# Attention of a one-core transformer block: from a loop over pairs of heads to one straight program

## The chip, the core and the metric

One core of a Trainium2 chip runs the whole block in one launch. The metric is the device time of that launch in microseconds. The engines are PE (matmuls; PEld is its weight load), DVE, ACT, POOL and SP; each runs its own list of instructions in order, and semaphores order them against each other. SP computes nothing here: it issues DMAs.

## What is computed

A layer norm, causal attention with 16 heads of 32 (4096 tokens, width 512, a linear bias by distance), and a mixture of experts beside it, all added to x:

```python
scores = jnp.einsum('bhqd,bhkd->bhqk', q, k) / jnp.sqrt(jnp.float32(hd))
scores = scores + (bias + causal)[None]
attn = jax.nn.softmax(scores, axis=-1)
out = jnp.einsum('bhqk,bhkd->bhqd', attn, v)
...
xn = _layernorm(x, axis=-1)
x = x + attention(xn) + ffn(xn)   # ffn: 4 of 32 experts and a shared one
```

## The kernel before

Six stages follow each other: projection, routing, the shared expert, attention (lines 523 to 971), the 32 experts, output. The change is in attention and in what the last two do with the softmax sums.

Attention goes over units: a unit is a head and a block of 512 queries, eight to a head. q and k of two heads stand in SBUF as rows (three rows of parts, a bias row pair, ones, and in q two rows for the negated row maxima). For each unit two passes over the keys run:

- Maxima. PE multiplies 128 queries by up to 512 keys into one of three banks `at_ps_a` (L905; on the diagonal a mask is added, L909), DVE reduces the bank to a maximum per query (L796). When the unit is through, DVE negates and joins them (L802). A *turn* brings them into a row: PE transposes (L915), DVE splits the row into a high and a low part (L809, L811), SP writes both into q by DMA (L852). The turn takes one of the three banks too.
- Scores. PE multiplies 128 keys (a key tile, kt) by the unit's 512 queries into one of three banks `at_ps_b` (L924; mask L928), maxima included, ACT takes the exponential (L729). Two key tiles are a *pair*; POOL adds the two exponentials of a pair (L765). A *burst* takes up to four pairs: PE multiplies them by v into `at_ps_o` (L946) and their sums by ones into `at_ps_s` (L952). After a unit's last burst ACT copies both banks (L736, L738: the step "out"), PE folds the four column groups of the copy into 32 rows in one of the `at_ps_a` banks (L964: the step "comb"), DVE copies that out (L817) and SP stores it in four DMAs (L865). The sums go out as four partial rows (L858).

The order is made by `attention_plan`: one list of steps for 16 units (two heads) that each engine walks through. Scores set its pace; maxima of the unit four ahead are put between them, by share (`done > n_max * ...`) or when a unit's turn is due (`TURN_LEAD` pairs before its first score). A turn comes after `TURN_LAG` maxima of the next unit, a burst when `BEHIND` pairs of the following window have been scored. The list runs in a hardware loop of seven turns (`Fori(0, ITS)`) and once more without loop; `numbered` gives each maximum, turn and fold its bank. All maxima of the first four units come ahead of the loop (`before`).

A head's q, k, bias rows and v come in eight DMAs over all 4096 columns (L840 to L846), when the last "out" of the head two before has freed the buffer (`head_done`). ACT's copies wait for the stores of the block two before:

```python
act.wait_ge(z_stored[u % 2], it * Z_STORE * NB + Z_STORE * (u // 2) + Z_STORE)
act.activation(o_sb[:, u % 2], ps_o[:, :], ACT.Copy).then_inc(o_free, 1)
```

The expert stage (L1336) loads the partial sums, adds them and takes the reciprocal on DVE (L1602 to L1607), and at its end SP stores the inverses and loads them as rows (L1436, L1438). The output stage (L1663) goes over 8 blocks of 512 tokens, 4 rows of tiles (k) in each: PE spreads the inverses over the rows of a head (L1847), DVE multiplies attention by them (L1792), ACT rounds to a high part (L1748), DVE takes the low part (L1782), PE multiplies by wo (12 matmuls, L1863) and adds the base by an identity matmul (L1866), DVE adds four gathered expert rows (L1818). POOL gathers those rows (L1722), ACT stores the block (L1759) and loads the base (L1740), SP loads the attention (L1708).

## Time and profile before

| | |
|---|---|
| device time, median of 3 runs | 4468.61 us (4468.34 to 4482.43) |
| profiled execution | 4471.12 us, its span 4469.3 us |
| mean granted clock of PE | 0.949 of 2.4 GHz |
| busy share PE / DVE / ACT / POOL | 88% / 57% / 37% / 49% |
| DMA | 369.22 MB, mean 83 GB/s |
| instruction queues of the DMA (q8, q14) | 2.95 MB and 1.65 MB |

The page cuts the span into 40 equal slices of 112 us. Each digit is the busy share in tenths; PEclk is the granted clock. Attention is in slices 12 to 33, the experts behind it up to the 38th.

```profile
PE   5995599999888998898899988988989987888787
PEclk9998799999979999999999999999999998999988
DMA  5575211111021011101110110111011006665487
```

An idle engine costs nothing unless the end waits for it. Idle time that the profile puts down to another engine's instruction has ended when that instruction ended; "issue" is time in which nothing that the profile shows was waited for. A row of a timeline that ends in x8 stands for eight instructions on end.

### The profile page before, as it was taken

The page shows a single profiled execution, that of the slowest core. Times are in us where ns is not written, and L with a number is a line of the kernel's source. Part 1 is how long each engine was busy: PE and PEld are TensorE (multiplying, and loading weights), DVE is VectorE, ACT ScalarE, POOL GpSimd, SP SyncE. Part 2 cuts the span into 40 slices and gives each one's busy share as a digit, 9 for nine tenths or more (in the row PEclk, how much of TensorE's full clock was granted, in tenths as well). Part 3 has the DMA queues.
Part 4 walks back from the last instruction along what each step waited for, and adds up shares of the span by engine and source line. Part 5 has one row for each costly group of instructions (what it writes and reads, how often), then busy time and mean ns, then how long its engine had stood idle before and what let it go on. Part 6 is the DMA issues. An engine that isn't in the chain of part 4 may idle for free. (4 is left out here: it accounts for less than half of the span.)

```text
span 4469.3 us, 75350 instructions
## 1 busy us (share of the span) xinstructions
PE 3933.3 (88%) x22091; PEld 2459.9 (55%) x22116; DVE 2528.0 (57%) x4395; ACT 1673.4 (37%) x3115; POOL 2172.4 (49%) x1979
## 2 busy tenths in 40 slices
PE   5995599999888998898899988988989987888787
PEld 4774488888744444444444444444444437877644
DVE  6766422222275655565566555655656636777666
ACT  1112000000035555555555555555555543433310
POOL 4434455000035655565555555655555655555465
PEclk9998799999979999999999999999999998999988
DMA  5575211111021011101110110111011006665487
GB/s 183 215 259 207 64 38 67 48 38 38 28 64 39 5 40 39 38 6 39 40 36 8 40 39 8 36 39 39 5 39 39 6 6 210 201 199 190 146 287 235
DMA packets 197182, 369.22 MB, mean 83 GB/s; under 512 B 40448, under 2 KB 107264, under 8 KB 191616
## 3 DMA queue, kind: packets, MB, share of 16 engines
q1 hardware_dynamic: 160224, 284.11, 20.7%
q0 software_dynamic: 19456, 50.42, 3.7%
q10 hardware_dynamic: 17120, 30.09, 2.1%
q8 instruction: 180, 2.95, 0.3%
q14 instruction: 202, 1.65, 0.1%
HBM read 245.16 MB, written 119.37 MB: 82 GB/s over the span
## 5 line engine op out<-in xcount | busy, mean ns | idle before, releaser
L765 POOL TENSOR_TENSOR at_both<-at_ex 128x512 f32<-128x512 f32 x1120 | 1349.9, 1233 | 1095.2 <-ACT at_ex L729 1092.4
L796 DVE TENSOR_REDUCE at_part_max<-at_ps_a 128x1 f32<-128x512 f32 (+3 forms) x2304 | 1338.6, 637 | 574.0 <-PE at_ps_a L905 430.9
L729 ACT ACTIVATE at_ex<-at_ps_b 128x512 f32<-128x512 f32 (+1 forms) x2304 | 1173.0, 597 | 716.5 <-PE at_ps_b L924 498.4
L924 PE MATMUL at_ps_b<-at_q,at_k 100*128 100x512 f32 (+1 forms) x2304 | 985.2, 430 | 101.7 <-ACT at_ex L729 74.1
L905 PE MATMUL at_ps_a<-at_k,at_q 98*128 98x512 f32 (+3 forms) x2304 | 971.2, 425 | 36.9 <-DMA at_k<-scratch_alibi_s 26.4
L924 PEld LDWEIGHTS at_ps_b<-at_q,at_k 100*128 100x128 f32 x2304 | 450.3, 196 | 396.9 <-issue 207.3
L946 PE MATMUL at_ps_o<-at_ex,at_v 128*32 128x512 f32 (+1 forms) x4608 | 576.8, 596 | 60.5 <-POOL at_both L765 56.9
L905 PEld LDWEIGHTS at_ps_a<-at_k,at_q 98*128 98x128 f32 x2304 | 455.5, 198 | 174.0 <-DVE at_part_max L796 99.2
L1305 PE MATMUL sh_ps_h<-sh_fT,kept_shared_in 128*128 128x512 f32 x2112 | 495.0, 391 | 23.8 <-DMA sh_fT<-scratch_fT_part 23.8
L1305 PEld LDWEIGHTS sh_ps_h<-sh_fT,kept_shared_in 128*128 128x128 f32 x2112 | 398.1, 189 | 107.2 <-DMA sh_fT<-scratch_fT_part 24.7
L1257 DVE TENSOR_TENSOR sh_hid<-sh_ps_h,sh_gate 128x512 f32<-128x512 f32 x88 | 60.9, 692 | 538.9 <-ACT sh_gate L1238 538.9
L952 PE MATMUL at_ps_s<-at_both,at_ones 128*32 128x512 f32 x2240 | 341.9, 582 | 0.0
L1238 ACT ACTIVATE sh_gate<-sh_ps_h 128x512 f32<-128x512 f32 x88 | 52.7, 598 | 666.3 <-PE sh_ps_h L1305 666.3
L946 PEld LDWEIGHTS at_ps_o<-at_ex,at_v 128*32 128x32 f32 x4608 | 120.8, 111 | 311.6 <-issue 205.0
L1641 PE MATMUL ex_ps_h<-ex_xT,ex_w_in 128*128 128x256 f32 (+1 forms) x2304 | 282.2, 283 | 6.9 <-POOL ex_w_in L1464 5.6
L1641 PEld LDWEIGHTS ex_ps_h<-ex_xT,ex_w_in 128*128 128x128 f32 (+1 forms) x2304 | 281.2, 182 | 10.6 <-issue 6.0
L1464 POOL TENSOR_TENSOR ex_w_in<-ex_raw_in,ex_w_in 128x1408 fp32r<-128x1408 f32 x64 | 205.4, 3227 | 162.8 <-DVE ex_w_in L1556 162.8
L817 DVE COPY at_z<-at_ps_a 128x128 f32<-128x128 f32 x128 | 37.3, 291 | 384.0 <-PE at_ps_a L964 384.0
L1317 PE MATMUL sh_ps_y<-kept_shared_out,sh_hid_part 128*128 128x512 f32 x1056 | 253.7, 389 | 0.0
L1653 PE MATMUL ex_ps_y<-ex_w_out,ex_hid_part 128*128 128x512 f32 (+1 forms) x576 | 165.1, 436 | 67.3 <-DVE ex_hid_part L1592 67.3
L1317 PEld LDWEIGHTS sh_ps_y<-kept_shared_out,sh_hid_part 128*128 128x128 f32 x1056 | 198.3, 188 | 41.3 <-DVE sh_hid_part L1263 0.3
L749 POOL MEMSET at_q<- 4x4096 f32 x1 | 3.5, 3506 | 435.9 <-POOLq L1178 435.9
(170 smaller groups left out, 3940.8 us busy)
## 6 DMA issues: line engine op xcount, KB each, us to landing
at_q<-scratch_q_part SPq DMA_DIRECT2D x48, 512.0 KB
at_k<-scratch_k_part SPq DMA_DIRECT2D x48, 512.0 KB
ex_raw_in<-in_w_gate SPq DMA_DIRECT2D x32, 704.0 KB, 4.4
ex_raw_in<-in_w_up SPq DMA_DIRECT2D x32, 704.0 KB, 6.3
scratch_fT_part<-pr_fT SPq DMA_DIRECT2D x8, 2048.0 KB, 17.8
scratch_q_part<-pr_qk_part SPq DMA_DIRECT2D x16, 1024.0 KB, 5.3
scratch_k_part<-pr_qk_part SPq DMA_DIRECT2D x16, 1024.0 KB, 8.6
sh_fT<-scratch_fT_part SPq DMA_DIRECT2D x8, 2048.0 KB, 8.7
```

Source lines behind the costliest of these rows:

```text
L729: act.activation(ex[:, pair % P_SLOTS, b % 2, c0:], ps_b[b % 3][:, c0:], ACT.Exp).then_inc(b_free, 1)
L765: pool.tensor_tensor(both[:, s, c0:], ex[:, s, 0, c0:], ex[:, s, 1, c0:], ALU.add).then_inc(both_done, 1)
L796: dve.reduce_max(part_max[:, i % TB, k0 // MAXW:k0 // MAXW + 1], ps_a[slot][:, 0:width], AX.X).then_inc(a_free, 1)
L905: mm = pe.matmul(bank[:, 0:width], q[g][0:R_MAX, i * P:(i + 1) * P], k[g][0:R_MAX, k0:k0 + width], start=True, stop=not diagonal)
L924: mm = pe.matmul(ps_b[b % 3][:, c0:], k[g][0:R_ALL, kt * P:(kt + 1) * P], q[g][0:R_ALL, j * BLK + c0:(j + 1) * BLK], start=True, stop=r < 0)
L946: pe.matmul(ps_o[y * HD:(y + 1) * HD, c0:], v[g][:, kt, :], ex[:, s, kt % 2, c0:], start=kt < TB, stop=kt >= TB * j)
L952: mm = pe.matmul(ps_s[y * HD:(y + 1) * HD, c0:], ones[:, :], both[:, s, c0:], start=p < TB, stop=p >= 2 * j + 2 - TB)
L1305: mm = pe.matmul(ps_h[n % 2][:, g], w_in[:, j, g, c, f * P:(f + 1) * P], fT[:, s, i, c], start=c == 0 and x == 0, stop=c == KC - 1 and x == 2)
L1317: mm = pe.matmul(ps_y[:, k], hid_part[:, n % 2, i, k * P:(k + 1) * P], w_out[:, j, f], start=f == 0 and x == 0, stop=f == FC - 1 and x == 2)
L1464: pool.tensor_tensor(w_in[:, i, 1, g], raw_in[:, i, g], as_f32(w_in[:, i, 0, g]), ALU.subtract).then_inc(in_lo, 1)
L1641: mm = pe.matmul(ps_h[n % 2][0:FP[f], g], w_in[:, i, b, g, c, f * P:f * P + FP[f]], xT[:, a, c], start=c == 0 and m == 0, stop=c == KC - 1 ...
L1653: mm = pe.matmul(ps_y[:, s], hid_part[0:FP[f], a, f, s * P:(s + 1) * P], w_out[0:FP[f], i, b, f], start=f == 0 and m == 0, stop=f == FC - ...
```

## The change

1. Attention is one straight list of steps for all 128 units. There is no loop, no `numbered`, and no steps that belong to the turn before. Each engine walks the whole list once, with constants in its waits. The pace of maxima is 2 for each pair of scores; in the last eighth they are spread so that they end ahead of the last unit. `TURN_LAG` is 5, `BEHIND` is 3, and a burst comes exactly `BEHIND` pairs after its window, whatever unit those belong to.
2. q, k, the bias rows and v come in pieces of 512 columns, eight DMAs each, every piece with its own count (`loaded[h % 2][c % 2]`). The 16 pieces of the first two heads stand at the head of the list, ahead of all turns. For later heads a piece stands after every second burst, from the head's last "out" on; SP waits for that burst (`v_done`) and for the piece two before.
3. `s_sb` is folded with `o_sb` (four more matmuls into the same bank), DVE takes the reciprocal of the folded sums and multiplies. `att_sum` and `att_inv`, their stores and loads, DVE's sums in the expert stage, and the spread matmuls and products of the output stage are gone.
4. ACT's copies wait for the fold of the unit two before (`a_done`) in place of the stores. `neg_max` has two buffers. DVE's step "comb" keeps the wait for the stores of the unit two before.

```diff
-TURN_LAG = 3
+TURN_LAG = 5
-BEHIND = 2
+BEHIND = 3
+N_U = H * NB
...
     ahead = 1 + stream.index(("turn", WRAP - 1))
-    before = [("load", 0, 0)] + stream[:ahead]
+    plan = [("load", h, c) for h in range(2) for c in range(NB)] + stream[:ahead]
     queue = stream[ahead:]
-    queue += [(s[0], s[1] + n_u, *s[2:]) for s in stream[:ahead]]
...
+    final = N_P // 8
+    rate = sum(s[0] == "max" for s in stream) / N_P
...
+        at = pair + 0.5 * half
+        target = rate * at
+        if at > N_P - final:
+            before = rate * (N_P - final)
+            target = before + (n_max - before) * (at - N_P + final) / (final - 2 * NB - TURN_LEAD)
         while queue:
-            if done > n_max * (pair + 0.5 * half) / (N_P - AHEAD) and not due:
+            if done > target and starts[queue[0][1]] - TURN_LEAD > pair:
                 break
...
+        if loads and n_v % 2:
+            plan.append(("load", *loads.pop(0), n_v))
...
-            if len(windows) > 1 and windows[-1][3] == min(BEHIND, GROUP):
+            if windows[0][1] + windows[0][3] + BEHIND == pair:
                 burst()
```

ACT, DVE, SP and PE in attention:

```diff
-                            act.wait_ge(z_stored[u % 2], it * Z_STORE * NB + Z_STORE * (u // 2) + Z_STORE)
-                            act.activation(o_sb[:, u % 2], ps_o[:, :], ACT.Copy).then_inc(o_free, 1)
-                            act.wait_ge(s_stored[u % 2], it * 16 * NB + 16 * (u // 2) + 16)
-                            act.activation(s_sb[:, u % 2], ps_s[:, :], ACT.Copy).then_inc(o_free, 1)
...
+                        if u >= 2:
+                            act.wait_ge(a_done, numbers["comb", u - 2] + 1)
+                        act.activation(o_sb[:, u % 2], ps_o[:, :], ACT.Copy).then_inc(o_free, 1)
+                        act.activation(s_sb[:, u % 2], ps_s[:, :], ACT.Copy).then_inc(o_free, 1)
...
+                    if step[0] == "comb":
+                        _, u = step
+                        a = numbers[step]
+                        dve.wait_ge(a_done, a + 1)
+                        dve.reciprocal(inv[:, u % 2], ps_a[a % A_SLOTS][:, P:2 * P]).then_inc(inv_done, 1)
+                        dve.wait_ge(inv_done, u + 1)
+                        if u >= 2:
+                            dve.wait_ge(z_stored[u % 2], 16 * TB * (u // 2))
+                        dve.tensor_tensor(z_sb[:, u % 2], ps_a[a % A_SLOTS][:, 0:P], inv[:, u % 2],
+                                          ALU.mult).then_inc(a_free, 1)
...
+                def load(h, c):
+                    g, cols = h % 2, slice(c * BLK, (c + 1) * BLK)
+                    if h >= 2 and c == 0:
+
+                        sp.wait_ge(head_done, h - 1)
+                    if c >= 2:
+
+                        wait_piece(sp, h, c - 2)
+                    done = loaded[g][c % 2]
+                    rows = slice(h * HD, (h + 1) * HD)
+                    for dst, src, order in ((q[g], "q_part", (0, 1, 0)), (k[g], "k_part", (0, 0, 1))):
+                        for r, part in enumerate(order):
+                            sp.dma_start(as_f32(dst[r * HD:(r + 1) * HD, cols]), t[src][part, rows, cols]).then_inc(done, 16)
+                    if h < 2 and c == 0:
+
+                        sp.wait_ge(ones_dve, 2 + h)
+                    sp.dma_start(as_f32(k[g][3 * HD:3 * HD + 2, cols]), t["alibi_s"][h, :, cols]).then_inc(done, 16)
+                    sp.dma_start(v[g][:, c * TB:(c + 1) * TB, :].rearrange("p t d -> p (t d)"),
+                                 t["v"][h, :, c * TB * HD:(c + 1) * TB * HD]).then_inc(done, 16)
+
+                for step in plan:
+                    if step[0] == "load":
+                        if len(step) > 3:
+
+                            sp.wait_ge(v_done, step[3] + 1)
+                        load(step[1], step[2])
...
+                        if kt == 0:
+
+                            pe.wait_ge(row_loaded[u % 2], 32 * (u // 2 + 1))
...
+                        pe.wait_ge(o_free, 2 * u + 2)
+                        wait_slot(pe, a)
+                        bank = ps_a[a % A_SLOTS]
+                        for n, src in enumerate((o_sb, s_sb)):
                             for y in range(TB):
-                                mm = pe.matmul(bank[y * HD:(y + 1) * HD, 0:P], fold[:, :], o_sb[:, u % 2, y * P:(y + 1) * P],
-                                               start=True, stop=True)
+                                mm = pe.matmul(bank[y * HD:(y + 1) * HD, n * P:(n + 1) * P], fold[:, :],
+                                               src[:, u % 2, y * P:(y + 1) * P], start=True, stop=True)
```

The expert and the output stage:

```diff
-                dve.wait_ge(sums_loaded, 16 * TB)
-                for part in range(1, TB):
-                    dve.wait_ge(sums_added, part - 1)
-                    dve.tensor_tensor(sums[:, 0], sums[:, 0], sums[:, part], ALU.add).then_inc(sums_added, 1)
-                dve.wait_ge(sums_added, TB - 1)
-                dve.reciprocal(inv[:, :, :], sums[:, 0]).then_inc(inv_made, 1)
...
-                sp.wait_ge(inv_made, 17)
-                sp.dma_start(inv_rows[:, :], t["att_inv"]).then_inc(inv_made, 16)
...
+                    act.wait_ge(att_loaded[i], 16 * it + 16)
                     for c in range(KC):
-                        act.wait_ge(z_made, b * KC + c + 2 * KC + 1)
 
                         act.wait_ge(o_done, b * TB + TB)
-                        act.activation(z_part[:, i, 0, c], z[:, c % 2], ACT.Copy).then_inc(z_hi, 1)
+                        act.activation(z_part[:, i, 0, c], att[:, i, c], ACT.Copy).then_inc(z_hi, 1)
...
-                            if more:
-                                normal(it + i, 1 - i, k)
...
-                            if i == 0 or not last:
-                                inverses(it + i, 1 - i, k)
```

## Rows read from the trace of the kernel before

**Rows 1.** Attention stretches: us; busy PE, PEld, DVE, ACT, POOL; clock, DMA share, GB/s.

```profile
1600.00:1900.00 300.00, 272.44 (x1680) 131.97 (x1681) 179.46 (x348) 162.74 (x320) 167.03 (x139) 0.96 0.14 30
3400.00:3640.00 240.00, 230.38 (x1453) 113.91 (x1455) 151.17 (x290) 139.27 (x276) 147.43 (x123) 0.99 0.08 19
```

**Rows 2.** Waits of PE: line, releaser, us in total, times, longest.

```profile
PE at_ps_b L924 <- ACT at_ex L729: 74.1, 27, 10.6
PE at_ps_o L946 <- POOL at_both L765: 56.9, 93, 2.3
PE at_ps_b L924 <- issue: 21.8, 6, 3.9
PE at_ps_a L915 <- DVE at_neg_max L802: 18.3, 16, 1.2
```

**Rows 3.** Timeline, second head of a turn: start, us, instruction, [idle before].

```profile
1720.76 1.33 SPq L840 DMA_DIRECT2D at_q<-scratch_q_part  x3
1724.50 0.36 SPq L846 DMA_DIRECT2D at_v<-scratch_v  x1
1725.12 2.91 SPq L865 DMA_DIRECT2D scratch_att_v<-at_z  x4
1741.57 0.60 ACT L736 ACTIVATE at_o<-at_ps_o 128x512 f32<-128x512 f32 x1 [13.39 <-DMA scratch_att_v<-at_z]
1743.20 0.80 PE L924 MATMUL at_ps_b<-at_q,at_k 100*128 100x512 f32 x1 [10.58 <-ACT at_ex L729]
```

**Rows 4.** Timeline of PE, end of the loop's first turn.

```profile
1563.29 3.63 PE L946 MATMUL at_ps_o<-at_ex,at_v 128*32 128x512 f32 x16 [2.34 <-POOL at_both L765]
1573.36 0.79 PE L924 MATMUL at_ps_b<-at_q,at_k 100*128 100x512 f32 x1 [3.51 <-issue]
```

**Rows 5.** Stretches at the low clock around the two events.

```profile
1562.10:1568.90 6.80, 5.33 (x24) 1.16 (x24) 0.00 (x0) 0.20 (x1) 1.13 (x2) 0.50 0.01 3
1572.40:1579.20 6.80, 5.84 (x15) 3.60 (x17) 2.82 (x5) 3.83 (x6) 0.00 (x0) 0.50 0.40 95
1736.20:1749.80 13.60, 6.60 (x24) 3.57 (x28) 3.52 (x7) 5.02 (x10) 4.51 (x4) 0.50 0.25 55
```

**Rows 6.** Groups by line: busy us, mean ns, idle before.

```profile
L964 PE MATMUL at_ps_a<-at_o,at_fold 128*32 128x128 f32 x1024 | 51.9, 273 | 6.4 <-ACT at_o L736 6.4
L817 DVE COPY at_z<-at_ps_a 128x128 f32<-128x128 f32 x128 | 37.3, 291 | 384.0 <-PE at_ps_a L964 384.0
L1607 DVE RECIPROCAL ex_inv<-ex_sums 128x512 f32<-128x512 f32 x1 | 3.4, 3352 | 0.0
```

**Rows 7.** A sum of waits, and the timeline of DVE.

```profile
PEld at_ps_a L905 <- DVE at_part_max L796: 99.2, 357, 0.6
1723.89 4.89 DVE L796 TENSOR_REDUCE at_part_max<-at_ps_a 128x1 f32<-128x512 f32 x8 [0.47 <-PE at_ps_a L905]
```

**Rows 8.** SP: timeline, and the table of issues (KB, us to landing).

```profile
1596.43 1.32 SPq L852 DMA_DIRECT2D at_q<-at_max_row  x2
scratch_att_v<-at_z SPq DMA_DIRECT2D x512, 16.0 KB, 1.4
```

**Rows 9.** Timeline of attention's start; the scores' line (first and last start).

```profile
1233.48 0.37 SPq L846 DMA_DIRECT2D at_v<-scratch_v  x1
1243.19 0.45 PE L905 MATMUL at_ps_a<-at_k,at_q 98*128 98x128 f32 x1 [26.38 <-DMA at_k<-scratch_alibi_s]
L924 PE MATMUL at_ps_b<-at_q,at_k x2304: 277/401/797, 1269.4 to 3670.8; 100*128 100x512 f32 x192
```

**Rows 10.** Output stage: timeline, stretch, group, chain.

```profile
4233.81 0.45 SPq L1436 DMA_DIRECT2D scratch_att_inv<-ex_inv  x1
4284.00:4311.00 27.00, 21.84 (x65) 13.13 (x65) 17.62 (x29) 2.52 (x4) 17.80 (x16) 0.88 0.82 283
L1847 PE MATMUL ou_ps_i<-kept_inv_rows,ou_spread 16*128 (+1 forms) x64 | 38.9, 696 | 16.2 <-DVE ou_spread L1777 11.8 <-DVE ou_z L1792 4.4
4291.58 2.94 PE ou_ps_z L1863 x12
```

More of the change, by code:

```diff
@@ L523 @@
 MAXW = 512
[L524 removed]
 WRAP = 4
 TURN_LEAD = 3
[L527 removed]
+TURN_LAG = 5
 GROUP = 4
[L529 removed]
+BEHIND = 3
 P_SLOTS = 8
 A_SLOTS = 3
+N_U = H * NB
 def first_column(j, kt):
     return 2 * P if j > 1 and kt >= TB * j + 2 else 0
[L539 to L547 removed]
 def attention_plan():
[L552 to L553 removed]
+    stream, turn, since = [], None, 0
+    for u in range(N_U):
         j = u % NB
[L555 removed]
         for i in range(TB * j, TB * j + TB):
@@ L594, in attention_plan @@
     b = pair = n_v = 0
-    windows, outs, combs = [], [], []
+    windows, outs, combs, loads = [], [], [], []
     burst_of = {}
@@ L614, in out @@
             combs.append(step[1])
-            if step[1] == NB - 1:
-                plan.append(("load", 0, 1))
-    for u in range(n_u):
-        pairs = 2 * (u % NB) + 2
-        for p in range(pairs):
+            if step[1] % NB == NB - 1 and step[1] // NB + 2 < H:
+                loads.extend((step[1] // NB + 2, c) for c in range(NB))
+    for u in range(N_U):
+        for p in range(2 * (u % NB) + 2):
             for half in range(2):
@@ L631, in attention_plan @@
             pair += 1
-            if len(windows) > 1 and windows[-1][3] == min(BEHIND, GROUP):
+            if windows[0][1] + windows[0][3] + BEHIND == pair:
                 burst()
     while windows:
-        maxima(pair, 0)
         burst()
-        pair += GROUP
-    maxima(2 * pair, 0)
-    out()
+        out()
     plan.append(("comb", combs.pop(0)))
-    assert not combs and pair >= N_P
-    last = [s for s in plan if s[1] < n_u and s != ("load", 0, 1)]
-    before, n_before = numbered(before, 0)
-    plan, N_A = numbered(plan, n_before)
-    last, _ = numbered(last, n_before)
-    return before, plan, last, N_A, b, N_P, n_v, burst_of
+    assert not combs and not loads and not queue and pair == N_P
+    numbers, n = {}, 0
+    for step in plan:
+        if step[0] in ("max", "turn", "comb"):
+            numbers[step] = n
+            n += 1
+    return plan, numbers, burst_of
 def attention_phase(nc, t, kept):
     ctx, sb, ps, sem = open_scope(nc)
-    before, plan, last_plan, N_A, N_B, N_P, N_V, burst_of = attention_plan()
-    N_U = 2 * NB
+    plan, numbers, burst_of = attention_plan()
     R_MAX = 3 * HD + 2
     R_ALL = R_MAX + 2
+    LOADS = 16 * 8
     with ctx:
@@ L742, in _ @@
-                with act.Fori(0, ITS) as it:
-                    work(it, plan)
-                work(ITS, last_plan)
+                for step in plan:
+                    if step[0] == "score":
+                        _, u, b, kt, c0 = step
+                        pair = b // 2
+                        act.wait_ge(b_done, b + 1)
+                        if b % 2 == 0:
+                            wait_taken(act, pair)
+                        act.activation(ex[:, pair % P_SLOTS, b % 2, c0:], ps_b[b % 3][:, c0:],
+                                       ACT.Exp).then_inc(b_free, 1)
+                    if step[0] == "out":
+                        _, u, n_v = step
+                        act.wait_ge(v_done, n_v + 1)
+                        if u >= 2:
+                            act.wait_ge(a_done, numbers["comb", u - 2] + 1)
+                        act.activation(o_sb[:, u % 2], ps_o[:, :], ACT.Copy).then_inc(o_free, 1)
+                        act.activation(s_sb[:, u % 2], ps_s[:, :], ACT.Copy).then_inc(o_free, 1)
+                        if u % NB == NB - 1:
+                            act.sem_inc(head_done, 1)
@@ L1417, in _ @@
                 sp.dma_start(raw_wo[:, :, :], t["wo"].rearrange("(c p) n -> p c n", p=P)).then_inc(wo_loaded, 16)
-                with nc.allow_non_contiguous_dma(reason="256 KB, once"):
-                    for part in range(TB):
-                        sp.dma_start(sums[:, part], t["att_sum"][:, part].rearrange("h (p j) -> p h j", p=P)).then_inc(sums_loaded, 16)
                 def work(it, last):
```

422 lines of the change are left out of this document (150 added, 272 removed).

## The prediction

> **What bounds the kernel now.** I read the page first (engine shares and the 40 slices) to see that attention, from 1243 to 3678 us, is more than half of the span and that PE is its busiest engine. Then the stretches: a normal 300 us of attention has 272.44 us of PE work at a granted clock of 0.96, while DVE, ACT and POOL are each busy for 60% or less, and the last stretch, which no turn of the loop interrupts, has 230.38 us in 240 us at 0.99 [rows 1]. So PE is the bound, and what can be won in attention is PE's idle time and the time it works at the low clock. The waits of PE, summed over the whole span, say what ends that idle time: 74.1 us in 27 waits of the scores for ACT, 56.9 us in 93 waits of the bursts for POOL, 21.8 us in which nothing that the profile shows was waited for, 18.3 us for the row maxima [rows 2].
>
> The timeline then shows what "for ACT" means. Once in each of the first seven turns of the loop, where the second head of the turn begins, SP issues the whole next head in 512 KB pieces (1720.76 to 1724.86), behind these the four small stores of the finished block (1725.12). ACT's copy of a later block waits for those stores and sits idle for 13.39 us; the exponentials are queued behind that copy, and PE idles for 10.58 us [rows 3]. At the end of each turn the maxima run out, the last burst waits 2.34 us for POOL and, after the jump back, PE waits another 3.51 us [rows 4]. After both events the clock is at its lower level (0.50 of 2.4 GHz) and PE works 5.33, 5.84 and 6.60 us in those stretches at half pace [rows 5].
>
> **The change part by part.** The sum is made against the profiled execution (4471.1 us; its span is 4469.3).
>
> *The copy's wait.* ACT's copies now wait for a fold on PE, not for stores, and a head arrives in eight pieces. The stall goes: 10.58 us of idle and at most 6.60/2 = 3.3 us of slow clock, so 10.6 to 13.9 us. I take 12, seven times: -84 us (-74 to -97).
>
> *The loop's end.* Straight code has no jump and no running dry. Per turn 2.34 + 3.51 us [rows 4], some 2 us of smaller waits beside them (one is in the 18.3 us [rows 2]), and (5.33 + 5.84)/2 = 5.6 us of slow clock [rows 5]: 7.7 to 13.3 us. I take 10, seven times: -70 us (-54 to -93).
>
> *Later bursts.* Of the 56.9 us for POOL, 8 x 2.34 = 19 us stand at ends of turns; the other 38 us are 85 waits of about half a microsecond. A burst that comes one pair (two scores and two maxima) later covers them. PE is next in line: -35 us (-20 to -38). The turn that followed its maxima at once is spaced now; half of the 18.3 us stood at ends of turns: -8 us.
>
> *The fold of the sums.* PE folds s_sb too. The present fold is 1024 matmuls in 51.9 us [rows 6], so up to 0.4 us per block and, by its concurrent column groups, about 0.22 us more per block: 128 x 0.22 = 28 us. DVE's step behind it grows: today a copy of 291 ns [rows 6]; then a reciprocal of 128x128 and a multiplication. No row shows that reciprocal; 128x512 took 3352 ns [rows 6], a quarter is 838 ns, and with a start cost I estimate 0.95 us; the multiplication as the copy, 0.3 us. DVE holds the bank of the fold 1.25 us and not 0.29, 0.96 us longer. Maxima are queued behind it on DVE, and PE has three banks only. Is there slack? DVE does 8 maxima in 4.89 us, 0.61 each, PE makes one beside each score in about 0.49 (12 matmuls of that size in 2.94 us [rows 10]), and the weight load ahead of a maximum already waits for DVE 357 times [rows 7]. Between two bursts of four pairs PE has to see the fold and five maxima off DVE before it can issue the eighth. With 0.29 us that is 0.15 + 0.29 + 5 x 0.61 = 3.5 us against 3.6 us of PE's own work: just even. With 1.25 us it is late by what was added, less what DVE now idles before the first maximum (0.47 us in [rows 7], less behind other folds). I put fold and wait together at 0.7 us per block: 128 x 0.7 = +90 us. If DVE's time were hidden it would be +28; without any slack 1.2 us per block, +154.
>
> *Pieces against turns.* In the new order the turn of the last unit of a head stands 2.5 pairs ahead of that unit's first score and no burst between them (3 pairs and a four-pair burst of about 3 us before). The lead on PE falls from about 6 us to 4 x 0.49 plus masks, some 2.6 us. The row's way takes: transpose, two DVE steps, SP's two issues 1.32 us, landing 1.4 us after the last if it behaves as the small stores do [rows 8]. That alone is about 3.1 us. And in 14 heads a piece stands ahead of it on SP: eight issues, 4.1 us by the present load [rows 3], let go only when the burst ahead has ended. SP is free 4.1 us after the burst, the row lands about 6.4 us after it, the score wants it at 3.7: PE waits 2.7 us, behind it the maxima and the next burst. The nearest row for what such a gap does to the clock is the 2.34 us wait, after which 5.33 us ran at half pace [rows 4, 5]; I add 1.7 us. 14 x 4.4 = +62 us (0 if the lead suffices, +110 if row and clock cost most).
>
> *The start.* SP issues 16 pieces, 128 DMAs, before the first turn's rows. Today the only load ahead is out by 1233.9 and the first score is at 1269.4 [rows 9]. One piece costs SP 3.8 us or so; from 1233.9, when the first is out, 15 x 3.8 = 57 us bring the first row to 1291. DVE may not overwrite its row buffer for the third unit before the first row has landed, so 11 maxima of 0.61 us are left, and the first score comes at about 1301: +32 us (+20 to +40).
>
> The Trainium skill speaks against such pieces: its page "DMA: Bandwidth & Descriptors", section "Bandwidth", asks for 1 MB per DMA and gives 138 GB/s for one of 64 KB. By that figure the two heads' 7.2 MB take an estimated 52 us, less than SP's 57 us of issues, so it would move the start only if the transfers of a piece did not overlap; that is a rival, below.
>
> *After attention.* The three additions and the reciprocal of 3352 ns [rows 6] stood on DVE between two experts: -4 us (0 to -6). At the end of the experts a store and a load of the inverses, from 4233.81, stood ahead of the output stage [rows 10], and its first matmuls waited for inverses and a product: about -6 us (0 to -9). In the output stage PE loses the spread matmuls (38.9 us in all, 4.9 us per block), which are on its chain, and DVE the product. A block takes a little under 27 us; the DMA engines are 82% busy in one, so 22 us is the floor [rows 10]. The output's store and the next load of the base are then late next; I take 24, seven times: -19 us (-10 to -33).
>
> **Sum:** -84 - 70 - 35 - 8 + 90 + 62 + 32 - 4 - 6 - 19 = -42 us: 4429 us in a profiled run. That run stood 2.5 us above the median of the runs, so I forecast 4427 us. About 13 us (0.3%) is what a measurement can tell from no change.
>
> **The rivals.** *The new waits are hidden* (windows behind folds have slack, rows come in time): only the 28 us of PE work stay of the 90, and the 62 fall away: -166 us, 4303 us. For it: DVE is 60% busy. Against: the 357 waits of the weight load. Chance 0.20.
> *Slower: DVE sets the pace behind every fold*. The place is the window between the fold and the next burst; the price the full 1.2 us per block, +154 in place of +90: +22 us, 4491 us. It decides from (90 + 42)/128 = 1.03 us per block on. For it: half of the maxima's windows are just even now. Against: every head has diagonal maxima of 128 to 384 columns, which take DVE less. Chance 0.18.
> *Pieces run one by one*. If the eight DMAs of a piece each cost the 1.4 us to land in series, 16 pieces take 179 us and not 57: +122 on top, 4549 us. Against: eight DMAs of 3.6 MB in all, the last issued at 1233.48, had landed by 1243.19 [rows 9], so they overlap. Chance 0.04. By the 0.95 us that the Trainium skill's page "DMA: Bandwidth & Descriptors" has for a DMA of 64 KB in "Bandwidth", this case would come to an estimated 4492 us.
> *The stall is not removed*. DVE's product still waits for the stores of two blocks ago, and SP can be late with them behind pieces: 84 us stay, 4511 us. Against: each piece is an eighth and is issued once in two bursts. Chance 0.04.
>
> **How the numbers follow.** The forecast's own case (4385 to 4465 us) has 0.48; something between the cases 0.06. Range 4295 to 4500: it takes in the hidden case and the slower one, and leaves out the last two and tails. Faster by over 0.3%: 0.20 and most of the forecast's case, 0.66; within 0.3%: 0.13; slower: 0.21.
>
> **What would show it.** Right: no copy of ACT over 2 us late for a store; no gap of 3.5 us with nothing waited for; DVE reciprocals near 0.95 us and, behind them, maxima of PE waiting for DVE; one wait of PE per head for a row at the last unit, near 2.7 us, with the clock low behind it; first score near 1301; blocks of the output stage near 24 us. Wrong: if the time per head stays under 135 us, the folds are hidden; if the waits for rows are absent, the lead was enough.

## The result, and the profile after

The changed kernel takes 4359.09 us (median, 4354.2 to 4363.4), the kernel before, run beside it, 4473.52 us. The ratio is 0.9742 with a 95% interval of 0.972 to 0.9764. The forecast was 4427 us. Between the two profiled runs the difference is 110.5 us (4471.12 to 4360.57), where the sum said 42.

The page of the changed kernel, its 40 slices (of 109 us each):

```profile
span 4358.8 us, 66326 instructions
PE   5996499999949999999999999999999997888867
PEclk9998799999969999999999999999999998999988
DMA  5666211111020000101010101010101005565678
```

PE is at nine tenths or more in every slice from the 13th to the 33rd; before, 12 of the 22 attention slices stood at eight. The stretch from the first score to the last, in the form of [rows 1], before and after:

```profile
1269.40:3670.80 2401.40, 2204.84 (x13644) 1065.78 (x13667) 1428.45 (x2765) 1305.09 (x2563) 1348.01 (x1118) 0.96 0.13 29
1295.70:3602.90 2307.20, 2243.21 (x14651) 1081.03 (x14682) 1528.92 (x2892) 1324.91 (x2556) 1354.76 (x1119) 0.99 0.09 27
```

PE is busy for 97% of it at a granted clock of 0.99. Before it was busy for 92%, at 0.96.

What PE's time was can be split further, by going through the stretches whose granted clock is 0.50 as [rows 5] do, all of them between the first and the last score. I take half of the work done there as lost to the low clock (an estimate, as in [rows 5]).

| us, first to last score | idle | PE's work at the low clock | lost by it | the rest |
|---|---|---|---|---|
| before | 196.6 | 113.3 in 24 stretches | 56.7 | 2148.1 |
| after | 64.0 | 54.8 in 11 | 27.4 | 2215.9 |

So 133 us of idle time and 29 us of slow clock are gone, and 68 us of other time have come, for the fold.

The waits of PE, in the form of [rows 2]:

```profile
PE at_ps_b L887 <- DMA at_q<-at_max_row: 33.4, 19, 2.5
PE at_ps_a L865 <- DVE at_max_row L789: 31.4, 1, 31.4
PE at_ps_a L865 <- DVE at_part_max L772: 18.4, 75, 0.4
PE at_ps_b L887 <- ACT at_ex L722: 1.4, 4, 0.8
PE at_ps_o L907 <- POOL at_both L750: 1.4, 1, 1.4
```

All four rows of [rows 2] are down to 1.4 us or less, or gone: 74.1 us for ACT and 56.9 us for POOL are 1.4 each, 18.3 us for the row maxima are 1.1, and 21.8 us of "issue" are away. New are 33.4 us in which scores wait for a row of maxima, and 31.4 us once, at the start. DVE's new step, and the scores' line, which answers to [rows 9]:

```profile
L795 DVE RECIPROCAL at_inv<-at_ps_a 128x128 f32<-128x128 f32 x128 | 122.5, 957 | 300.9 <-PE at_ps_a L928 300.9
L887 PE MATMUL at_ps_b<-at_q,at_k x2304: 277/400/792, 1295.7 to 3602.9; 100*128 100x512 f32 x192
```

So the 110.5 us split at four points, read from the first and last starts of the lines of scores and of expert matmuls. The first score comes 26.2 us later (1295.7, was 1269.4). From the first score to the last it takes 2307.3 us, was 2401.3: -94.0. From there to the last matmul of the experts 559.6 us, was 561.2: -1.6. From that matmul (4162.5 us, was 4231.9) to the end 196.3 us, was 237.3: -41.0.

The start, on SP. The 16 pieces are followed by the first rows (seven issues that wait for each other):

```profile
1223.72 1.29 SPq L816 DMA_DIRECT2D at_q<-scratch_q_part  x3
...
1285.58 0.35 SPq L821 DMA_DIRECT2D at_v<-scratch_v  x1
1286.04 11.19 SPq L837 DMA_DIRECT2D at_q<-at_max_row  x7
```

A row that comes late, on DVE, SP and PE, as one of 19:

```profile
2121.70 0.28 DVE L789 TENSOR_TENSOR at_max_row<-at_ps_a,at_max_row 4x128 fp32r<-4x128 f32 x1
2122.36 0.35 SPq L821 DMA_DIRECT2D at_v<-scratch_v  x1
2122.75 6.00 SPq L837 DMA_DIRECT2D at_q<-at_max_row  x4
2125.05 0.79 PE L887 MATMUL at_ps_b<-at_q,at_k 100*128 100x512 f32 x1 [1.95 <-DMA at_q<-at_max_row]
```

The row is ready on DVE at 2121.98, SP is busy with a piece until 2122.71, and the score starts 2.3 us after the row's issue. PE idles for 1.95 us. The stretch around it (columns as in [rows 1]):

```profile
2124.20:2131.00 6.80, 5.95 (x26) 2.42 (x30) 1.66 (x4) 1.19 (x2) 1.36 (x2) 0.50 0.00 1
```

5.95 us of work at 1.2 GHz, so 3 us lost beside 2 us of idle time. Such a stretch stands at 10 of the 19 waits; at others of the same length, such as 1.95 us at 1838.74, the clock stays up.

The output stage: a block of it, and the chain that ended last with the starts of two blocks.

```profile
4201.00:4223.00 22.00, 17.01 (x56) 12.01 (x55) 14.34 (x20) 2.19 (x4) 17.12 (x17) 0.88 0.95 338
```

```profile
4200.67 5.48 PE ou_ps_z L1764 x12
4223.52 4.51 PE ou_ps_z L1764 x12
4245.15 5.48 PE ou_ps_z L1764 x12
```

From the first block's start (4178.94) to the eighth's (4333.26) it is 154.3 us, 22.0 us per block. Before it was 185.2 us (4258.43 to 4443.62), 26.5 per block. The DMA share is 0.95 now, 0.82 in [rows 10]. The chain that ended last lies wholly in this stage. Its shares of the span, before and after, are these:

```profile
PE 3%; DVE 1%; DMA 0%; issue 0%; ACT 0%; DVEq 0%; ACTq 0%
DVE 2%; PE 1%; issue 1%; DMA 0%; DVEq 0%; ACTq 0%
```

Before, it went over PE's matmuls, the spread matmuls among them. Now a block's way is PE's first row of tiles (12 and 2 matmuls, 5.4 to 6.7 us), then DVE's 16 additions of gathered rows, 0.75 to 0.82 us each. No DMA stands in it between two blocks.

### The profile page after: what moved, and what is told of

It is laid out like the page before. It is cut to its first block and busy times, and to the rows that moved or that the text cites. A ratio compares the mean times of both kernels' runs of the same rounds, so it can differ in the third digit from the quotient of the medians.

```text
span 4358.8 us, 66326 instructions
## 1 busy us (share of the span) xinstructions
PE 3931.5 (90%) x23044; PEld 2466.8 (57%) x23076; DVE 2602.9 (60%) x4486; ACT 1691.8 (39%) x3109; POOL 2175.2 (50%) x1979
## 3 DMA queue, kind: packets, MB, share of 16 engines
q1 hardware_dynamic: 197680, 281.54, 19.1%
## 5 line engine op out<-in xcount | busy, mean ns | idle before, releaser
L750 POOL TENSOR_TENSOR at_both<-at_ex 128x512 f32<-128x512 f32 x1120 | 1355.5, 1234 | 1021.7 <-ACT at_ex L722 1019.2
L722 ACT ACTIVATE at_ex<-at_ps_b 128x512 f32<-128x512 f32 (+1 forms) x2304 | 1201.7, 596 | 799.8 <-PE at_ps_b L887 534.6
L865 PE MATMUL at_ps_a<-at_k,at_q 98*128 98x512 f32 (+3 forms) x2304 | 988.8, 431 | 75.2 <-DVE at_max_row L789 31.4
L887 PE MATMUL at_ps_b<-at_q,at_k 100*128 100x512 f32 (+1 forms) x2304 | 975.5, 425 | 42.7 <-DMA at_q<-at_max_row 33.4
L865 PEld LDWEIGHTS at_ps_a<-at_k,at_q 98*128 98x128 f32 x2304 | 445.7, 193 | 283.2 <-DVE at_part_max L772 144.3
L795 DVE RECIPROCAL at_inv<-at_ps_a 128x128 f32<-128x128 f32 x128 | 122.5, 957 | 300.9 <-PE at_ps_a L928 300.9
```

Of the source, the lines that this page charges most:

```text
L722: act.activation(ex[:, pair % P_SLOTS, b % 2, c0:], ps_b[b % 3][:, c0:], ACT.Exp).then_inc(b_free, 1)
L750: pool.tensor_tensor(both[:, s, c0:], ex[:, s, 0, c0:], ex[:, s, 1, c0:], ALU.add).then_inc(both_done, 1)
L865: mm = pe.matmul(bank[:, 0:width], q[g][0:R_MAX, i * P:(i + 1) * P], k[g][0:R_MAX, k0:k0 + width], start=True, stop=not diagonal)
L887: mm = pe.matmul(ps_b[b % 3][:, c0:], k[g][0:R_ALL, kt * P:(kt + 1) * P], q[g][0:R_ALL, j * BLK + c0:(j + 1) * BLK], start=True, stop=r < 0)
```

## The experiments

Each ran beside the kernel before on the same chip; that kernel's medians over the four rounds are 4469.75 to 4478.11 us. "Changed" is 4359 us. The 95% intervals of the ratios are 0.0015 to 0.0022 to either side, some 7 to 10 us; differences between two experiments are taken from medians and carry both.

**1. The fold without the division.**

```diff
-                        dve.reciprocal(inv[:, u % 2], ps_a[a % A_SLOTS][:, P:2 * P]).then_inc(inv_done, 1)
-                        dve.wait_ge(inv_done, u + 1)
...
-                        dve.tensor_tensor(z_sb[:, u % 2], ps_a[a % A_SLOTS][:, 0:P], inv[:, u % 2],
-                                          ALU.mult).then_inc(a_free, 1)
+                        dve.tensor_copy(z_sb[:, u % 2], ps_a[a % A_SLOTS][:, 0:P]).then_inc(a_free, 1)
```

> The changed kernel (4359 us), with a plain copy of the folded numerator on DVE in place of reciprocal and multiplication; PE still folds the sums, so the division is left out. Theory 1, that of the forecast: DVE's hold of the bank costs PE 0.48 us per block (0.7 less 0.22 for PE's own work), so this is 61 us faster, about 4298 us. Theory 2: the windows behind the folds have slack, as the 18 us in 75 waits of the maxima for DVE suggest; 5 to 20 us faster, 4340 to 4355 us, and the waits of the maxima's line for DVE go.

4306.95 us, ratio 0.9627: 52 us faster, 0.41 us per block. That is nearer to theory 1. Split as above, attention has 61 us less of idle time and other work (0.48 us per block, as forecast) but 37.0 us lost to the clock for 27.4. The waits that the weight load of the maxima has for DVE, the kind of [rows 7], fell to 101.2 us in 349 from 144.3 us in 475 in the changed kernel; PE's own row of waits (18.4 us) could not have told it:

```profile
PEld at_ps_a L862 <- DVE at_part_max L772: 101.2, 349, 0.9
```

**2. No fold of the sums at all.** The same, and

```diff
-                        for n, src in enumerate((o_sb, s_sb)):
+                        for n, src in enumerate((o_sb,)):
```

> As the copy alone, and PE does not fold the sums either (four matmuls per block fewer; ACT still copies them, the division is left out). Theory 1: 90 us faster than the changed kernel, 4269 us. Theory 2: PE's part alone, 28 us, and 5 to 20 us of DVE: 4311 to 4326 us. If the 0.4 us that the four matmuls stand for on the busy account (51.4 us in 1024) did not overlap with the others, PE's part would be up to 51 us.

4263.72 us, ratio 0.9533: 95 us below the changed kernel, where 90 was forecast. The step from run 1 is 43 us. That looks like most of the 51.4 us of busy time, but 15 us of it are slow clock (21.9 us lost, for 37.0); idle time and PE's other work fall by 28 us, the figure of the forecast. Why run 1 has more low-clock stretches stays open.

**3. A second reciprocal.**

```diff
+                        dve.reciprocal(inv2[:, u % 2], ps_a[a % A_SLOTS][:, P:2 * P]).then_inc(inv_done, 1)
-                        dve.wait_ge(inv_done, u + 1)
+                        dve.wait_ge(inv_done, 2 * u + 2)
```

> The changed kernel with a second reciprocal of the same sums into a second buffer, in series, so that DVE holds the bank for 0.96 us more (128 times); nothing else differs. Theory 1: no slack is left, so all of it shows: +123 us, 4482 us. Theory 2: slack of about 1 us per window is left, so it costs under 30 us; if slack is just used up by the first one, between +60 and +100 us.

4494.0 us, ratio 1.0051: +135 us, 1.05 us per block for 0.96 us of DVE, against 123 by theory 1. PE now waits for the bank itself:

```profile
PE at_ps_a L867 <- DVE at_z L801: 97.4, 126, 1.3
```

PE's idle time grows by 95 us, 0.74 us per block, and another 31 us are slow clock (58.4 us lost, for 27.4). So the second step finds little slack, where the first, with the multiplication, showed 0.41 us. The rival "slower" of the forecast stood one such step away.

**4. Bursts one pair earlier**, `BEHIND = 2` in place of 3.

> The changed kernel with bursts one pair earlier, as before the change (BEHIND 2). The forecast's term: the waits of the bursts for POOL come back, about half a microsecond at 85 bursts, so +35 us, 4394 us, and the waits of the bursts' line for POOL go from 1.4 to about 38 us. Rival: with the bursts earlier, other waits shrink by as much (the banks of the scores are free sooner), within 10 us of 4359.

4334.84 us, ratio 0.9692: 24 us faster, against both. The waits for POOL did come back, but the waits for rows are gone from the list:

```profile
PE at_ps_o L907 <- POOL at_both L750: 27.6, 55, 2.1
```

So a pair of delay bought 26 us of bursts and cost 33 us of rows, one or two in each head: with `BEHIND` 3 no burst stands between the last turn of a head and its score. In idle time that is 6 us in all (58.1 for 64.0). The rest of the gain is the clock: 4.9 us lost, for 27.4.

**5. The kernel before without its loop**, on each engine:

```diff
-                with pe.Fori(0, ITS) as it:
+                for it in range(ITS):
```

> The kernel before (4473 us), its list of steps for two heads written out eight times in a row on all five engines in place of the hardware loop; order, waits and loads as they were. What is taken away is the jump alone. Theory 1: PE's 3.51 us with nothing waited for and half of the slow clock behind it (2.9 us) go, seven times: 25 to 45 us faster, 4428 to 4448 us; the copy's stall of 10.6 us stays in every second head. Theory 2, from the heads' times (every second head took 26.3 us more than its neighbours and only 17 to 20 of it were costed): the jump cost more than PE's own wait, because the other engines start again as well: over 60 us faster.

4434.16 us, ratio 0.9909: -37 us, theory 1. The stall is where it was, and such a head (the sixth) has 26.4 us in its third unit against 13.6 in the head ahead of it:

```profile
ACT at_o L736 <- DMA scratch_att_v<-at_z: 87.1, 7, 13.2
```

**6. Whole heads, and 7. ACT's wait restored.** Eight DMAs for all columns (head 1 behind the first turns, later ones in place of a first piece); and in the second kernel also ACT's old wait.

```diff
-                loads.extend((step[1] // NB + 2, c) for c in range(NB))
+                loads.append((step[1] // NB + 2, 0))
...
-                    g, cols = h % 2, slice(c * BLK, (c + 1) * BLK)
+                    g, cols = h % 2, slice(0, S)
```

```diff
                             act.wait_ge(a_done, numbers["comb", u - 2] + 1)
+                            act.wait_ge(z_stored[u % 2], 16 * TB * (u // 2))
```

> The changed kernel (4359 us), with q, k, bias rows and v of a head in eight DMAs over all columns as before the change: head 0 at the start, head 1 behind the first four turns, later heads at the same place as the first piece. ACT's copy still waits for a fold. Without the 128 issues ahead of the first row the start is some 30 us shorter. Theory 1 (the swap of ACT's wait removed the stall): 4300 to 4335 us, no stall of 10 us in any head. Theory 2 (the pieces removed it, and the stores, late behind 3.6 MB, now stop DVE's product and with it the banks of the maxima): 14 heads by 5 to 10 us on top, 4380 to 4470 us.

> As whole_head, and ACT's copy of the block's numerator waits for the stores of the block two before as well, as it did before the change. Theory 1: the stall of 10.6 to 13.9 us per loaded head is back, 14 times, 150 to 190 us above whole_head. Theory 2: DVE's wait had it already, within 30 us of whole_head.

4314.22 and 4318.91 us (0.9643 and 0.9655). Neither has the stall: with large loads and the old wait, ACT waits for no store. Both of my causes for its end fall. Of the 45 and 40 us over the changed kernel 27 and 25 are the start (the first score is at 1268.5 and 1270.9); the other 18 and 15 lie between first and last score, 10 and 6 of them in the clock. And the second run's waits of PE, like the first's, still have the rows:

```profile
PE at_ps_b L887 <- DMA at_q<-at_max_row: 30.7, 30, 1.8
PE at_ps_a L865 <- DVE at_part_max L773: 18.5, 75, 0.4
```

30 waits with no pieces to stand ahead of them: the lead is too short by itself.

**8. and 9. The place of the load, in the kernel before.** The step of the load moved behind the fold and its stores; then one more burst later.

```diff
             if step[1] == NB - 1:
-                plan.append(("load", 0, 1))
+                late.append(("load", 0, 1))
...
             plan.append(("comb", combs.pop(0)))
+        while late:
+            plan.append(late.pop(0))
```

> The kernel before (4471 us) with one step moved: the load of the next head 0 stands behind the fold of the head's last block, and so behind that block's four stores on SP, where it stood ahead of them; eight DMAs of all columns, ACT's wait for the stores and the loop as they were. New theory (since the run whole_head_copy_waits had both the whole load and ACT's wait and no stall): the stall came of the order on SP's queue, the stores landing behind 3.6 MB; the stretch of 25.6 us in every second head falls to the 13.6 of its neighbour, seven times 12: 84 us faster, 4387 us, and no copy of ACT waits over 2 us for a store. The forecast's theory (the wait itself or the size of the load): within 10 us of 4471.

> The kernel before (4475 us), the load of the next head 0 one more burst later than in before_store_first (4422 us), so behind the stores of the head's last block and further from those of the next; everything else as before. Theory 1 (the stall is a matter of the load's place among the stores on SP's queue alone): the 33 us in which ACT's copy still waited for stores shrink to under 10, and the second half of the 84 us comes back: 4390 to 4400 us. Theory 2 (ACT's wait, or the size of the load, keeps a part): it only moves to a later block, 4415 to 4430 us.

4422.23 us (0.9879) and 4394.82 us (0.9828): 56 us faster in the first, where 84 were expected, and 75 in the second. SP in the first of them, to be held against [rows 3]: stores first, then the load.

```profile
1718.31 1.84 SPq L867 DMA_DIRECT2D scratch_att_v<-at_z  x4
1720.36 1.32 SPq L842 DMA_DIRECT2D at_q<-scratch_q_part  x3
```

```profile
ACT at_o L738 <- DMA scratch_att_v<-at_z: 33.1, 7, 5.2
```

The third unit fell from 25.6 to 13.2 us as foreseen, but the stores of the next block now stand behind the load and ACT waits up to 5.2 us for them: the fourth unit went from 14.2 to between 18.1 and 19.1. In the second run the load stands behind the next block's stores too. No copy waits for a store, and 75 us are gained with ACT's wait, large loads and loop all as before. The stall was the order of loads and stores on one queue. The changed kernel has the good order without my having meant it: its list puts a piece behind the burst and the fold, so SP has issued that block's stores first.

The Trainium skill, "DMA: Bandwidth & Descriptors", section "Queues, rings and completion order", says that on each DMA engine descriptors are consumed in ring order. Here the four small stores issued from 1725.12 behind eight loads held ACT until 1741.57 [rows 3], where such a store lands in 1.4 us [rows 8]; the trace agrees.

**10. All maxima, and so all turns, eight maxima earlier.**

```diff
-        target = rate * at
+        target = rate * at + 8
...
-            before = rate * (N_P - final)
+            before = rate * (N_P - final) + 8
```

> The changed kernel with all maxima, and with them the turns, eight maxima ahead of their old place in the list (four pairs); the same steps otherwise. Theory 1, that of the forecast: the lead of the last unit's turn was too short, so the 33 us of waits of the scores for a row go and most of the 51 us of low clock beside them (half pace, so some 20 us): 40 to 60 us faster, 4300 to 4320 us. Theory 2: the row is late because a piece stands ahead of it on SP wherever it comes, and the wait only moves: within 15 us of 4359.

4315.15 us, ratio 0.9647: 44 us faster, theory 1. The waits for rows are one of 0.9 us, attention has 31.0 us of idle time for 64.0 and loses 4.8 us to the clock for 27.4, and a head's time is 141.8 us in 13 of 15 cases, where the changed kernel has 143 to 147.

**11. Running dry without a jump.** Maxima of two heads spread over all pairs but the last two, and the bursts made up at the end of two heads.

```diff
+        part, local = divmod(at, 2 * NB * (NB + 1))
+        target = 2 * rate * NB * (NB + 1) * (part + min(1, local / (2 * NB * (NB + 1) - 2)))
...
+        while windows and u % (2 * NB) == 2 * NB - 1 and u < N_U - 1:
+            burst()
+            out()
```

> The changed kernel (4359 us), its straight list paced as the loop's was: within every two heads the maxima are spread over all pairs but the last two, and at the end of two heads all waiting bursts are made before the next score; no jump. It prices the part of the loop's end that is not the jump. By the forecast's step (70 us for ends of turns, of which the jump alone measured 37): +33 us, 4392 us (+20 to +50). By what is missing in the sum so far (some 36 us more gained than priced): +60 to +80 us, 4420 to 4440 us. Rival: the list without a loop hides it, within 10 us.

4342.98 us, ratio 0.9698: 16 us faster, which none of the three foresaw. POOL's waits are back at the ends (10.9 us in 8), but the quicker pace brings some turns earlier, and the rows cost 18.9 us in 14 waits, not 33.4. The run changes two things at once, so it prices neither.

**12. Start and lead.** As 10, with the first loads spread:

```diff
-    plan = [("load", h, c) for h in range(2) for c in range(NB)] + stream[:ahead]
+    plan = [("load", 0, c) for c in range(WRAP)]
+    for step in stream[:ahead]:
+        plan.append(step)
+        if step[0] == "turn":
+            plan.append(("load", 0, WRAP + step[1]))
...
-    windows, outs, combs, loads = [], [], [], []
+    windows, outs, combs, loads = [], [], [], [(1, c) for c in range(NB)]
```

> The changed kernel with all maxima eight earlier (as maxima_earlier, which was 44 us faster) and the first loads spread: four pieces of head 0, then one behind each of the first four turns, then head 1 behind every second burst. Theory 1: the first score comes at about 1269 as before the change and both gains add: 4359 - 44 - 26 = 4289 us. Theory 2: the late pieces stop maxima of the units 4 to 9, and only the lead's gain is left, 4315 us.

4281.72 us, ratio 0.9565. Both gains add; the first score comes at 1264.7:

```profile
L891 PE MATMUL at_ps_b<-at_q,at_k x2304: 277/400/775, 1264.7 to 3525.4; 100*128 100x512 f32 x192
```

**13. The division in small steps from a copy.**

```diff
+                    if pending and step[0] == "max":
+                        quarter(*pending.pop(0))
...
+                        dve.tensor_copy(folded[:, u % 2], ps_a[a % A_SLOTS][:, 0:2 * P]).then_inc(a_free, 1)
+                        pending = [(u, n) for n in range(PARTS + 1)]
```

> As start_and_lead, and DVE copies the folded bank out at once (128x256, about 0.45 us) and frees it; the reciprocal is made from the copy in four parts of 128x32, each ahead of a maximum, and the multiplication ahead of the fifth. Theory 1 (the 52 us between reciprocal and plain copy come of the bank held and of maxima queued behind one long step): 30 to 45 of them come back, 4245 to 4260 us. Theory 2 (DVE has no room in the windows, in one piece or in five): within 10 us of start_and_lead, or slower by the start costs of four more steps.

4353.13 us, ratio 0.9727: 71 us slower than 12. The groups of DVE say why:

```profile
L778 DVE RECIPROCAL at_inv<-at_folded 128x32 f32<-128x32 f32 x512 | 173.4, 340 | 23.3 <-PE at_ps_a L954 19.0
L784 DVE TENSOR_TENSOR at_z<-at_folded,at_inv 128x128 f32<-128x128 f32 x128 | 75.3, 588 | 0.1
L823 DVE COPY at_folded<-at_ps_a 128x256 f32<-128x256 f32 x128 | 54.3, 424 | 304.4 <-PE at_ps_a L954 304.4
```

Together 303.0 us, against 122.5 + 37.3 = 159.8 for reciprocal and multiplication of 12. DVE has little room behind the fold, so 143 us more of DVE cost 71 us, although the bank was free after 0.42 us. The four start costs are not all of it: the multiplication from SBUF took 38 us more than the one from PSUM (75.3 for 37.3), for a reason that is shown at the end.

**14. The fold ahead of the burst.**

```diff
+        while combs:
+            plan.append(("comb", combs.pop(0)))
         plan.append(("burst", u, n_v, first, p0, n))
-        while combs:
-            plan.append(("comb", combs.pop(0)))
```

> The changed kernel (4359 us) with the fold ahead of the burst and not behind it: PE folds, then makes the burst, about 3 us of work that needs nothing of DVE, while DVE divides. Theory 1 (the hold costs because maxima are next on PE and on DVE): most of the 52 us that the reciprocal costs and a part of PE's wait for the plain copy go, 40 to 60 us faster, 4300 to 4320 us. Theory 2 (DVE lacks time in the windows as such): within 15 us of 4359.

4328.41 us, ratio 0.9673: 31 us faster. The direction is theory 1's, the size falls short of its 40. PE waits a little ahead of the fold instead, 7.5 us in all. The larger part of what is missing is the clock: the waits for rows are still there, and 45.3 us are lost behind them for 27.4, in a kernel whose other PE time fell by 48 us.

```profile
PE at_ps_a L865 <- DVE at_part_max L772: 8.3, 36, 0.4
PE at_ps_a L928 <- DVE at_part_max L772: 7.5, 32, 0.3
```

**15. and 16. All three, and with bursts one pair earlier.** 12 and 14 together; then `BEHIND = 2` as well.

> start_and_lead (4282 us) with the fold ahead of the burst. If the gains add, 40 to 60 us below it: 4222 to 4242 us; if fold_ahead gains nothing, 4275 to 4285 us.

> all_three with bursts one pair earlier. In behind_2 the waits of the bursts for POOL came back (27.6 us) but the waits for rows and their low clock went, and it was 24 us faster. With the maxima earlier no row is late at either setting. Theory 1 (the forecast's term for later bursts): 25 to 38 us slower than all_three. Theory 2: earlier bursts are better for a reason of their own, so it is faster than all_three.

4242.09 us (ratio 0.9486, 0.9471 to 0.9502) and 4253.4 us (0.9509). The first is the fastest of all, 117 us below the changed kernel and 40 below 12: with the rows early, moving the fold is worth its 40. Its attention, from the first score to the last:

```profile
1262.60:3481.70 2219.10, 2188.25 (x14684) 1076.30 (x14684) 1535.58 (x2892) 1306.30 (x2556) 1352.62 (x1119) 1.00 0.11 30
```

PE is busy for 98.6% of it at the full clock: what is left there is PE's own work. With the rows early, the later bursts are worth 11 us, not 35; the intervals of the two ratios just overlap.

## Why the prediction was right or wrong

The direction was right, the size was not: 110.5 us for 42. The terms between first and last score were to give -45 and gave -94; the end of the program was to give -29 and gave -43; the start cost 26 for 32.

*The fold of the sums* (+90): measured +95. The window count of 3.5 against 3.6 us fits: the slack was nearly used up. By the times of runs 1 and 2 PE's four matmuls look too small in the term (0.22 us per block, measured 0.34) and DVE's hold too large (0.48, measured 0.41). With the clock taken out both are the forecast's, 28 and 61 us; the 5 us of difference are slow clock, which the term left out. The reciprocal itself is 957 ns for an estimate of 0.95 us. The rivals on this point (hidden, and 1.03 us per block) are both refuted by runs 1 to 3.

*The copy's wait* (-84): the size held, the cause failed. "ACT's copies now wait for a fold on PE, not for stores, and a head arrives in eight pieces" names two causes, and runs 6 and 7 show the stall away without either. Runs 8 and 9 show it to be the load's place: -75 us by that alone. I had read in [rows 3] that the stores stood behind the loads, and drew the conclusion for the waiting engine, not for the queue. "The stall is not removed" is refuted too.

*The loop's end* (-70) and *the later bursts and the spaced turn* (-35 and -8): here and in the stall is most of the miss. All gains in attention were to be 84 + 70 + 35 + 8 = 197 us. What the runs leave for them is 94 + 95 (fold) + 44 (rows) = 233: 36 us more. The idle time in these terms was about right. They hold 172 us of it (7 x 10.58, 7 x 7.85, 35 and 8), and from before the change to run 10, where no row is late, idle time fell from 196.6 to 31.0 us, by 166.

The step that failed is the slow clock in the first two terms. "I take 12" and "I take 10" leave 1.4 us for it behind each stall and 2.1 us at each end of a turn, 25 us in all, where the sentences ahead of them had worked out up to 3.3 and 5.6 us from [rows 5]. No reason was given for taking less. The low-clock stretches of all seven stalls cost 2.8 us each and those at the seven ends 4.2. Over the whole of attention the clock cost 56.7 us before and 4.8 in run 10: 52 us gained for 25, which is 27 of the 36.

By single events the account is less clean. The jump alone is 37 us of the 233, and its idle time stands six times in [rows 2], not seven. The load's place is 75 (for 84). The other 121 us stand against 76 of the forecast, the 33 us left of the loop's end and the 43 of bursts and turn. How those divide isn't settled: run 11 was made for it and mixed two effects.

*Pieces against turns* (+62): measured 44 (run 10), and its cause was half wrong. The wait is there, 33.4 us in 19 for 14 of 2.7; the clock behind it too, 22.6 us (27.4 less the 4.8 of run 10) for 14 of 1.7. Against these 56 us stand 8 us that PE's other time grew in run 10. The example above does show a piece ahead of the row on SP, which is late by 0.7 us for it. But whole heads have as much wait in more places, so "a piece stands ahead of it on SP" is not what decides; the lead of the turn is, and the later burst took it (run 4). I had priced that edit as a gain of 35 us and its damage under another heading, so the edit by itself was never summed: it was a loss of 24 us, nearly all of it clock.

*The start* (+32): 26.2. First rows issued at 1286.04 for 1291; the mechanism is as told, and run 12 takes it all away. *Pieces one by one* is refuted by the same row: SP had issued the 128 DMAs in 62 us, and its issues set the pace. The Trainium skill, "DMA: Bandwidth & Descriptors", section "Bandwidth", has 0.95 us for a DMA of 64 KB; one after the other they would take an estimated 122 us, so here they overlapped.

*After attention.* Experts -1.6 (forecast -4) and the way into the output stage: from the last matmul of the experts to its first product with wo 16.4 us, was 26.5: -10 (forecast -6). The blocks: -31 for -19. I took 24 us per block although [rows 10] gave 22 as the floor of the DMA engines, expecting the store and the next load to be late; they are 0.95 busy and a block takes 22.0. That it meets the floor is in part luck: the chain goes over PE's first matmuls and DVE's additions, which the term did not count. Whether the DMA engines would hold a block at 22 us if DVE were faster isn't shown. This step is 12 us of the miss.

The misses add up: 36 + 18 (rows) + 12 + 4 (blocks and the way in) + 6 (start) - 5 (fold) - 2 (experts) = 69 us, and 110.5 - 42 is 68.5. That they close is no proof, as the 36 us are what the other figures leave. Nearly all lean to the same side: a gain was taken below what its row allowed, or a cost above what came.

## What to carry to other kernels

When an engine waits for a small store, look at what stands ahead of that store on the issuing queue before changing the wait: moving one load behind the stores of two blocks brought 75 us here. Count for an idle stretch both the idle time and the work at the low clock beside it, over all its occurrences: in this kernel the second was 57 us before the change, and it moved the results of runs 1, 4 and 14 by 10 to 22 us. Price an edit of order (a later burst, an earlier turn) by all that moves with it: count the lead of each chain that it shortens. Put a step that another engine will hold a bank for ahead of work which doesn't need that engine, and watch the waits of the weight load beside those of the matmul.

## What the runs showed of the hardware

The multiplication of 128x128 takes 291 ns with one operand in PSUM (run 12, 290 to 292) and 588 ns on average with both in SBUF (run 13), from 262 to 1015 ns:

```profile
L784 DVE TENSOR_TENSOR at_z<-at_folded,at_inv x128: 262/610/1015, 1289.7 to 3603.9; 128x128 f32<-128x128 f32 x128
```

What the long ones have is a wait inside the instruction, and the trace of run 13 shows for what. In 18 of the 128 cases no addition of POOL was running when the multiplication began: these took 262 to 292 ns. In the other 110 one was running, and the multiplication ended 0.14 to 0.16 us after that addition, whether the addition had 0.1 or 0.9 us left. The Trainium skill, "SBUF — State Buffer", section "SBUF: two separate sides", says that a DVE instruction with two SBUF inputs and a GpSimd instruction that reads SBUF exclude each other, and that the one which starts first holds off the other; the trace agrees for an addition of POOL that came first. POOL's additions (1234 ns each) fill over half of attention, so most multiplications meet one.

A reciprocal of 128x32 takes 340 ns, one of 128x128 957 ns, one of 128x512 3352 ns [rows 6]. From the larger two it is 6.2 ns per column with some 0.16 us ahead; four quarters cost 1.36 us where one whole costs 0.96.
